# Two reorderings on VectorE at the opening of an expert stage

**Profile.** One profiled execution on the slowest core, in us unless ns is written; L12 is line 12 of the kernel. 1 busy time (PEld: TensorE's weight loads), 2 busy tenths in 40 slices (PEclk: granted clock), 3 DMA queues, 4 the chain that ended last, 5 costly groups with the idle time before them and its releaser, 6 DMA issues.

```text
span 558.4 us, 18260 instructions
## 1 busy us (share of the span) xinstructions
PE 511.4 (92%) x7684; PEld 455.7 (82%) x7684; DVE 437.0 (78%) x1359; ACT 300.7 (54%) x745; POOL 187.0 (33%) x145
## 2 busy tenths in 40 slices
PE   5969899999999998899887788999999999899987
PEld 3858778888889876778675778999999999898987
DVE  1758857888888886745799999999898999997530
ACT  1626978888888878322356333545545445453420
POOL 0031455355544450223004206160606160606060
PEclk9995999999999999999997897999999999999999
DMA  7996000000000000100000000000000000000000
GB/s 293 354 431 234 2 1 2 2 1 1 2 1 2 1 2 0 39 2 1 1 2 2 2 3 3 12 4 12 4 12 4 6 10 13 4 12 4 12 4 20
DMA packets 8314, 21.17 MB, mean 38 GB/s; under 512 B 1340, under 2 KB 6588, under 8 KB 7720
## 3 DMA queue, kind: packets, MB, share of 16 engines
q1 hardware_dynamic: 7224, 18.33, 9.0%
q10 hardware_dynamic: 1008, 1.68, 0.8%
HBM read 18.82 MB, written 1.18 MB: 36 GB/s over the span
## 4 chain that ended last, share of the span: by engine, by line
PE 59%; DVE 21%; ACT 9%; issue 6%; POOL 3%; DMA 2%; SPq 0%; DVEq 0%; POOLq 0%; ACTq 0%
PE ps L674 11%; PE ps L621 8%; PE ps L340 7%; PE ps L402 6%; PE ps L365 5%; DVE act_h L1555 4%; PE ps L591 3%; ACT sm L780 3%; DVE onehot_lo L1530 3%; PE ps L393 3%; PE ps L658 3%; PE ps L553 3%; PE ps L420 2%; DVE best_i L1450 2%; DMA xT<-in_x_t 2%
## 5 line engine op out<-in xcount | busy, mean ns | idle before, releaser
L674 PE MATMUL ps<-ah,tables 128*128 128x128 f16 x1152 | 103.4, 221 | 0.7 <-DVE hT L1561 0.7
L621 PE MATMUL ps<-xh,tables 128*128 128x128 f16 x1152 | 99.8, 220 | 2.4 <-ACT act_h L975 2.4
L674 PE MATMUL ps<-al,tables 128*128 128x128 f16 x576 | 99.4, 220 | 0.2 <-issue 0.2
L621 PE MATMUL ps<-xl,tables 128*128 128x128 f16 x576 | 98.3, 220 | 0.0
L621 PEld LDWEIGHTS ps<-xh,tables 128*128 128x128 f16 x1152 | 89.7, 99 | 4.1 <-ACT act_h L975 2.7
L674 PEld LDWEIGHTS ps<-ah,tables 128*128 128x128 f16 x1152 | 89.9, 99 | 1.9 <-issue 0.8
L1707 POOL TENSOR_TENSOR al<-act_h,ah 128x1024 f16<-128x1024 f32 x36 | 75.4, 2129 | 42.7 <-ACT ah L983 42.7
L975 ACT ACTIVATE act_h<-ps,hscale 128x512 f32<-128x512 f32 x72 | 49.3, 687 | 47.8 <-PE ps L621 47.8
L1625 POOL TENSOR_TENSOR rinv<-rmsv,half_neg 108x8 f32<-108x8 f32 (+1 forms) x33 | 48.1, 1481 | 78.5 <-DVE rmsv L1090 78.4
L780 ACT ACTIVATE sm<-sm,nmax 108x108 f32<-108x108 f32 x176 | 65.3, 376 | 14.2 <-DVE nmax L1113 14.2
L1555 DVE SCALAR_TENSOR_TENSOR act_h<-ps,ascale,act_h 128x512 f32<-128x512 f32 x72 | 49.4, 743 | 16.8 <-PE ps L658 16.8
(11 more groups left out here) (175 smaller groups left out, 1009.7 us busy)
## 6 DMA issues: line engine op xcount, KB each, us to landing
tables<-in_down SPq DMA_DIRECT2D x1, 4096.0 KB, 28.7
tables<-in_up SPq DMA_DIRECT2D x1, 4096.0 KB, 36.9
xT<-in_x_t SPq DMA_DIRECT2D x6, 576.0 KB, 11.7
wq<-in_ffn_wq SPq DMA_DIRECT2D x1, 2048.0 KB, 23.2
out<-hT SPq DMA_DIRECT2D x9, 128.0 KB, 2.2
wq<-in_wq ACTq DMA_DIRECT2D x1, 1024.0 KB, 9.7
wo<-in_wo SPq DMA_DIRECT2D x1, 1024.0 KB, 18.6
tokw<-in_tok_w SPq DMA_DIRECT2D x6, 128.0 KB, 10.0
```

What stands on the lines that cost most here:

```text
L621: last = mm(ps[:, k % 2, i * 128:(i + 1) * 128], halves[:, k, part * WN + w0:part * WN + w0 + 128], x[:, f, ds(t * 128, 128)], start=f == ...
L674: last = mm(ps[:, 6 + f, 0:128], halves[:, WCH + 1 + c // HG, part * WN + w0:part * WN + w0 + 128], a[:, buf, c, :], start=c == 0 and n == ...
```

**Starting point.**

| what | us |
|---|---|
| time, median of 3 (lowest to highest) | 558.74 (558.12 to 562.71) |
| the profiled execution: its own time, its span | 560.17, 558.4 |
| busy: TensorE, VectorE, ScalarE, GpSimd | 511.4, 437.0, 300.7, 187.0 |
| VectorE busy from 300 to 310 us, and from 316 to 325 us | 9.97 and 8.96 |
| from 345 us to the end, TensorE waited for VectorE's products (L1555) and sums (L1561) | 1.9 and 0.7 |
| from 345 us to the end, VectorE waited for gate rounds (L658) | 16.8 |
| tile 0's first two gate rounds on TensorE: start, length; wait before its third round | 294.97, 1.77; 3.59 |
| TensorE from 324.38 us: two gate rounds of tile 1 (1.77), up-products of tile 0 from 326.08, similarities from 328.85 until | 332.4 |
| the two shifts and masks of tile 2's picks (L1488, L1489) | 0.20 and 0.19 |

**Reference program.**

```python
q = jnp.einsum('bnd,de->bne', x, w_q)
...
sim = jnp.einsum('pbnhd,hkpd->pbnhk', q, keys)
sx, ix = jax.lax.top_k(sim[0], TOPK)
sy, iy = jax.lax.top_k(sim[1], TOPK)
all_scores = (sx[..., :, None] + sy[..., None, :]).reshape(b, n, H, TOPK * TOPK)
...
scores, pk = jax.lax.top_k(all_scores, TOPK)
indices = jnp.take_along_axis(all_indices, pk, axis=-1)
...
h = jnp.einsum('bnd,bnhkd->bnhk', x, wd)
h = gelu_new(h)
h = jax.nn.softmax(scores, axis=-1) * h
out = jnp.einsum('bnhk,bnhkd->bnd', h, wu)
```

**Patch.**

`pick_best` is cut in two, `pick_places` (the search) and `pick_ranks` (the two operations on the places found). In the hand-written opening, the products of the first two gate rounds of tile 0 come ahead of `best_scores(1)`, the top scores and the first half of the places of tile 2 stand between `pick_places(1)` and `pick_ranks(1)`, the second half of its places between `choose(1)` and `one_hots(1)`, and the products of tile 1's first two rounds ahead of `pick_best(2)`. The lists of the other engines are unchanged.

```diff
--- before.py
+++ after.py
@@ -1443,7 +1443,7 @@
 
             def top_places(t, cs=range(NC2)):
 
-                dve.wait_ge(tops_ready, 1 if cs[-1] < NC2 - 1 else t + 2)
+                dve.wait_ge(tops_ready, 1 if t == 0 and cs[-1] < NC2 - 1 else t + 2)
                 if t:
                     dve.wait_ge(topi_kept, t)
                 for c in cs:
@@ -1475,7 +1475,7 @@
                     dve.wait_ge(ex_ready, t)
                 V.tensor_tensor(dif[:], best[:], best[:, :, 0:1].broadcast_to([128, FH, TOPK]), ALU.subtract).then_inc(dif_ready, 1)
 
-            def pick_best(t):
+            def pick_places(t):
 
                 dve.wait_ge(best_ready, t + 1)
                 if t:
@@ -1483,10 +1483,17 @@
                 for h in range(FH):
                     last = V.max_index(pick[:, h, :], best[:, h, :], comb[:, h].rearrange("p a b -> p (a b)"))
                 last.then_inc(pick_ready, 1)
+
+            def pick_ranks(t):
+
                 dve.wait_ge(pick_ready, t + 1)
                 places = pick[:].rearrange("p h k -> p (h k)").bitcast(i32)
                 V.tensor_scalar(pick_ab[:, 0, :], places, 3, None, ALU.logical_shift_right)
                 V.tensor_scalar(pick_ab[:, 1, :], places, TOPK - 1, None, ALU.bitwise_and).then_inc(pickab_ready, 1)
+
+            def pick_best(t):
+                pick_places(t)
+                pick_ranks(t)
 
             def choose(t, first=False):
 
@@ -1575,19 +1582,24 @@
             top_scores(1)
             one_hots(0, first=True)
             top_places(1)
+            gate_hidden(0, range(0, 2))
             best_scores(1)
-            gate_hidden(0, range(NR))
-            pick_best(1)
+            gate_hidden(0, range(2, NR))
+            pick_places(1)
+            top_scores(2)
+            top_places(2, range(FH))
+            pick_ranks(1)
             choose(1)
-            top_scores(2)
+            top_places(2, range(FH, NC2))
             one_hots(1)
-            top_places(2)
             best_scores(2)
+            gate_hidden(1, range(0, 2))
             pick_best(2)
             choose(2)
 
             def expert_step(t):
-                gate_hidden(t, range(0, 2))
+                if t > 1:
+                    gate_hidden(t, range(0, 2))
                 if t + 2 < NT:
                     top_scores(t + 2, range(0, FH))
                 gate_hidden(t, range(2, 3))
```

**Outcome.** Run time went down by 1.2%.

The changed kernel takes 552.59 us, median of 5 runs (550.26 to 555.17), against 559.18 us before (558.12 to 562.74): a ratio of 0.988, 95% interval 0.983 to 0.993. The profiled execution took 555.17 us, its span 553.4 us.

What follows compares the result with a forecast made beforehand. The prediction took TensorE to wait for VectorE where the change acts: 4.3 (wait) + 0.4 (earlier one-hots) + 1.5 (clock) = 6.2 us, less some 0.5, giving 553.0 us, between 550.5 and 556.5.

Steps and rivals of the forecast that it cites:

- the 4.34 us wait before tile 1's third gate round: TensorE's wait there for VectorE's products of tile 1's first two rounds was to go whole, giving 4.3 us.
- the clock behind it recovers: TensorE, granted 0.50 and 0.68 of its clock for 6.4 us behind the wait, was to regain some 1.5 us.
- 6.2 us, less 0.5: Total gain from wait, earlier one-hots and clock, less some 0.5 us lost where VectorE is nearly full.
- The step that failed: On VectorE, tile 1's first products ahead of tile 2's last search and choice were to remove the whole 4.34 us wait.
- the shorter list: Tile 1's two pick operations after GpSimd's low parts were to save VectorE up to 3.8 us; earlier one-hots added 0.4 us.
- VectorE's lead carried through whole: Afterwards TensorE was to wait only 2.6 us for VectorE, and VectorE 16.8 us for gate rounds, so its lead should last.
- Tile 1's one-hots: On VectorE, they were to end only about 1 us sooner, as more search stands ahead of the ranks.
- VectorE's lead behind the choice of tile 2: VectorE was to be about 4 us ahead once tile 2 is chosen.

**Why the prediction was right, and which step of it was wrong.**

**The main cause.** Two small VectorE operations on tile 1's picks (64 integers a partition) had stood beside GpSimd's low parts and were held until those ended: 2.01 and 2.18 us. With the search of tile 2 put between, they took 0.17 and 0.18 us. VectorE had no idle time there (busy 9.97 us of the 10 from 300 to 310 us before), so its list became shorter. From the transposes of tile 0's picks to the sums of tile 2's scores it went from 42.22 to 38.96 us: 3.84 us saved on the two operations, 0.58 lost on a subtraction that now met a low part (0.22 to 0.80 us). With this move alone the kernel took 554.17 us (0.991 of before). With the search still early but the two operations put back beside the low parts it took 556.92 us (0.996), against 554.09 (0.991) for the kernel that differs by that alone, and tile 2's first gate round came 3.21 us later.

The Trainium skill, "SBUF — State Buffer", section "Who interferes with whom", says that `tensor_scalar` can enter a mode that uses the port pair which VectorE shares with GpSimd, that the instruction which comes first keeps the pair to its end, and that a VectorE instruction with two inputs from SBUF meets GpSimd's reads too. The traces agree: the two operations took 2.00 and 2.17 us where they were put back, each ending with the low part, and the subtraction with two inputs took 0.80 instead of 0.22 us. The search, with one input, took 2.11 us for 16 rows beside the low parts as well as without them.

**Right: the bound and the total.** The prediction was that TensorE waits for VectorE, that the 4.34 us wait before tile 1's third gate round goes, and that the clock behind it recovers: 6.2 us, less 0.5. Measured: the wait gone, a clock of 1.00 where 0.50 and 0.68 had been granted, 1.79 us sooner from that round to the next transposes (1.5 forecast), 5.85 us at tile 2's first down-product, 5.4 us at the end of the profile, and 6.6 us between the medians.

**Wrong: what takes the wait away.** The step that failed put the 4.34 us down to the order: the products of tile 1's first two rounds ahead of tile 2's last search and choice; the shorter list counted for 0.4 us. With the order alone the wait did go, and tile 2's first down-product came 4.53 us sooner, but the kernel took 558.66 us, 0.998 of before with an interval that holds 1. TensorE then waited 1.44 us for the transposes of tile 2 and 2.46 us for the first GELU of tile 2, and worked at a granted clock of 0.53 behind that. Moving work within a full list moved the wait. Either move takes the same wait away (with the search alone 0.35 us of the 4.34 were left), so the sum came out whichever of them was the cause; that its main term fits, though it stood by the wrong move, is luck.

**What the sum left out: a second path, with a second hold.** ScalarE computes tile 3's exponents ahead of tile 2's GELUs, and they need tile 3's difference, the last step of `best_scores` on VectorE. In the changed kernel, and in all the runs with the search moved, tile 2's first gate round starts 12.39 us after that difference starts (358.43 less 346.04 us in the changed kernel). Ahead of the difference stand tile 3's sums (L1467), which have two inputs and meet tile 1's low parts. VectorE and GpSimd before, then in the changed kernel:

```profile
345.63 1.08 DVE L1467 TENSOR_TENSOR comb<-best_s 128x512 f32<-128x512 f32 x1
337.80 8.36 POOL L1707 TENSOR_TENSOR al<-act_h,ah 128x1024 f16<-128x1024 f32 x4 [2.13 <-ACT ah L983]
```

```profile
342.89 1.90 DVE L1467 TENSOR_TENSOR comb<-best_s 128x512 f32<-128x512 f32 x1
335.88 8.36 POOL L1719 TENSOR_TENSOR al<-act_h,ah 128x1024 f16<-128x1024 f32 x4 [0.32 <-ACT ah L983]
```

The same sums for tile 2, with no low part beside them, took 0.67 and 0.68 us. In all eight traces tile 3's sums end 0.54 or 0.55 us behind the last of tile 1's low parts, so those set when the difference comes. Before, GpSimd could start them only when VectorE had multiplied tile 1's first products, behind the choice of tile 2 (ScalarE waited 2.59 us for the products, GpSimd 2.13 us for ScalarE). With the search moved, VectorE is out of this path: it reaches the sums early and stands in the hold (the sums take 1.74 to 2.37 us in those six runs). So the order of the products matters little then: put tile 1's products back, and the time is 554.71 us; put tile 0's back, 554.09. A still shorter list, by this reading, would not bring the difference sooner; no run tests that. Nor was VectorE's lead carried through whole, as the forecast had it: of 3.17 us at its first search behind the choice of tile 2, 2.35 were left at the difference, and the longer hold took the 0.82 between.

Before, the distance from the difference to the gate round was 14.75 us, since TensorE's own wait and clock came later. So the shorter list gave the gain twice over: the difference came 2.35 us sooner and the distance fell by 2.36 us, together the 4.71 us at that gate round. With the order alone the choice of tile 2, which GpSimd converts ahead of tile 1's low parts, ended 2.6 us later; the difference came 0.46 us later than before, and the distance was 13.95 us, 1.56 of them above 12.39 behind the new wait and its lower clock.

**Sizes.** Tile 1's one-hots were forecast 1 us sooner and came 0.1 us sooner (39.05 instead of 39.19), because 3.1 us of tile 2's search, its places, now stand ahead of them: the saving shows only behind that search. VectorE's lead behind the choice of tile 2 was forecast at 4 us and was 3.2 (49.86 instead of 53.03 to the next search).

**Open.** The whole change is 1.6 us below the run with the search alone, but their ratios, 0.988 (0.983 to 0.993) and 0.991 (0.987 to 0.995), overlap. Their traces differ by 0.13 us at tile 2's first gate round and 0.4 at the end. Whether the products' new places give anything isn't settled. Nor is the last microsecond of the gain: the kernel with the two operations straight behind their own search, where they were hardly held (0.44 and 0.18 us), has a trace 0.2 us shorter than the whole change's and yet a median of 554.90 us. So the 6.6 us between the medians, from five executions each, may be high; the traces show 5.4.

**What to carry to other kernels.**

Here a short instruction at ten times its usual time told of a hold and not of work: look for what the neighbour engine ran, and whether it ended at the same moment. Fill that time with operations that took their usual time there. Where an engine's list is full up to a handover, shorten the list before reordering it, and follow every later consumer of that list, here GpSimd and ScalarE as well as TensorE, before counting a removed wait as a gain.

**What the runs showed that was not expected.**

The hold goes by the moment: the same two operations in the same place of the list took 2.00 and 2.17 us in one kernel, and 0.44 and 0.18 us in another where GpSimd's low parts had shifted so that the second met the seam between two of them.

The hold goes both ways. In the changed kernel GpSimd's conversion of tile 2's places, beside VectorE's one-hots (316.37 us, 1.20 us long), took 1.21 us, and the same conversion for tile 1 took 0.29:

```profile
297.37 0.29 POOL L1700 CAST top_i<-best_i 128x128 f16<-128x128 uint32 x1 [12.71 <-DVE best_i L1450]
...
316.52 1.21 POOL L1700 CAST top_i<-best_i 128x128 f16<-128x128 uint32 x1 [1.27 <-DVE best_i L1450]
```

The clock differed between executions in a stretch that the change doesn't touch: behind a wait of 1.78 us in both, the two rows of similarities of tile 2 took 2.13 and 2.48 us in the trace after, and 1.66 and 1.55 in the one before; the granted clock from 274 to 280 us was 0.72 and 1.00. That is one reason to count positions from a common point behind it.
